# Seven more idle products on TensorE, at two places of a gated cross-attention block

### Which function is being tuned?

```python
def reference(x, ctx_2048, g_xattn, g_ffn, w_gate, w_up, w_down):
    x = x + jnp.tanh(g_xattn[0]) * xattn(_layernorm(x), ctx_2048)
    x = x + jnp.tanh(g_ffn[0]) * ffn(_layernorm(x), w_gate, w_up, w_down)
    return x

# xattn: both operands rounded to fp8 codes, in blocks of 128 (x) and 128x128 (context)
#   einsum('emk,enk->emn', quant_dequant_act_1x128(x), quant_dequant_weight_128x128(w))
# ffn:
def h_bitlinear(x, w):
    xq = act_quant(fwht(x))      # Hadamard rotation, then 8 bits per token
    wq = weight_quant(w)         # round(w / mean|w|), clipped to -1, 0, 1
    return jnp.einsum('bsh,oh->bso', xq, wq)
# ffn(h) = h_bitlinear(silu(h_bitlinear(h, w_gate)) * h_bitlinear(h, w_up), w_down)
```

### What was edited?

Two calls of `keep_warm` are added to the TensorE program: three idle products between the turning of x's first tile and the first attention product, and four between the second rotation and the turning of the first codes. Everything else stays.

```diff
             keep_warm(4)
             transpose_x(0)
+            keep_warm(3)
             attend(0, 0)
             attend(0, 1)
             transpose_x(1)
...
             rotate_high(1)
             rotate_low(1)
+            keep_warm(4)
             transpose_codes(0)
             w_spread(1)
             gate(3)
```

### Where does the old version spend its time?

One profiled execution on the slowest core, in us unless ns is written; L12 is line 12 of the kernel. 1 busy time (PEld: TensorE's weight loads), 2 busy tenths in 40 slices (PEclk: granted clock), 3 DMA queues, 4 the chain that ended last, 5 costly groups with the idle time before them and its releaser, 6 DMA issues.

```text
span 85.6 us, 1200 instructions; the slowest of 8 cores (82.5 to 85.6 us)
## 1 busy us (share of the span) xinstructions
PE 66.5 (78%) x334; PEld 44.0 (51%) x334; DVE 68.2 (80%) x153; ACT 67.9 (79%) x110; POOL 48.9 (57%) x69
## 2 busy tenths in 40 slices
PE   0000879839999979849999999999899696998940
PEld 0000859623575447533645698754657475446930
DVE  1049989999954889899948999899999998888740
ACT  1696587999851999999299989999699999978200
POOL 4002799899951998993040003938999929943000
PEclk9999999999999999995699999999999999999999
DMA  0979999999999999999995000000000000000033
GB/s 0 305 186 301 314 295 322 325 364 352 345 314 329 333 360 348 352 325 333 371 325 195 0 0 0 0 0 0 8 0 0 0 0 0 0 0 4 16 111 126
DMA packets 3465, 14.89 MB, mean 174 GB/s; under 512 B 386, under 2 KB 1154, under 8 KB 1922
## 3 DMA queue, kind: packets, MB, share of 16 engines
q1 hardware_dynamic: 3312, 14.75, 51.8%
q10 hardware_dynamic: 146, 0.07, 0.3%
HBM read 14.29 MB, written 0.52 MB: 173 GB/s over the span
## 4 chain that ended last, share of the span: by engine, by line
PE 45%; ACT 20%; DVE 16%; issue 7%; DMA 4%; POOL 3%; DVEq 0%; ACTq 0%
ACT ternary L473 12%; PE bank L1162 11%; PE bank L1206 11%; PE bank L1273 8%; DMA x_sb<-own_dram 4%; PE bank L1133 4%; POOL ctx_sb L372 3%; PE bank L1238 2%; PE bank L1245 2%; DVE cam L703 2%; ACT hi L559 2%; PE bank L1151 2%; DVE lo L867 2%; ACT x_c L501 2%; DVE cols L758 2%
## 5 line engine op out<-in xcount | busy, mean ns | idle before, releaser
L473 ACT ACTIVATE ternary<-raw 128x2048 bf16<-128x2048 f32 (+1 forms) x12 | 19.4, 1620 | 0.3 <-DMA raw<-w_gate_dram 0.3
L1206 PE MATMUL bank<-ternary,xqT 128*128 128x512 bf16 x64 | 16.8, 407 | 0.1
L390 POOL TENSOR_SCALAR ternary<-ternary 128x2048 bf16<-128x2048 int16 (+1 forms) x6 | 10.9, 1817 | 6.8 <-DVE ternary L796 4.7
L478 ACT ACTIVATE ternary<-raw,cols 128x2048 int16<-128x2048 f32 (+1 forms) x7 | 11.5, 1637 | 2.8 <-DVE cols L788 2.8
L1162 PE MATMUL bank<-ctx_sb,stage 128*128 128x512 f32 x16 | 9.8, 750 | 1.3 <-POOL ctx_sb L372 1.3
L385 POOL TENSOR_SCALAR ternary<-raw,cols 128x2048 int16<-128x2048 f32 x4 | 8.4, 2098 | 2.8 <-DVE cols L788 2.8
L1206 PEld LDWEIGHTS bank<-ternary,xqT 128*128 128x128 bf16 x64 | 6.1, 102 | 7.1 <-issue 1.4
L1273 PE MATMUL bank<-ternary,raw 128*128 128x256 bf16 (+1 forms) x48 | 7.8, 308 | 0.8 <-ACT raw L573 0.8
L417 POOL TENSOR_TENSOR raw<-raw 128x512 f32<-128x512 f32 x4 | 6.9, 1741 | 1.8 <-DVE raw L889 1.8
L1114 PE MATMUL bank<-ident,cam 128*128 128x128 f32 x2 | 0.9, 462 | 8.9 <-DVE cam L703 8.8
L372 POOL TENSOR_SCALAR ctx_sb<-ctx_sb,cols 128x128 f32<-128x128 f32 x16 | 7.4, 484 | 0.2 <-DVE ctx_sb L748 0.2
(11 more groups left out here) (128 smaller groups left out, 163.4 us busy)
## 6 DMA issues: line engine op xcount, KB each, us to landing
raw<-w_gate_dram SPq DMA_DIRECT2D x4, 1024.0 KB, 13.4
raw<-w_up_dram SPq DMA_DIRECT2D x4, 1024.0 KB, 23.4
raw<-w_down_dram SPq DMA_DIRECT2D x4, 1024.0 KB, 32.4
ctx_sb<-own_dram SPq DMA_DIRECT2D x4, 256.0 KB, 6.0
x_sb<-own_dram SPq DMA_DIRECT2D x2, 256.0 KB, 3.3
out_dram<-x_sb SPq DMA_DIRECT2D x4, 128.0 KB, 2.1
ident<-identity_dram ACTq DMA_DIRECT2D x1, 64.0 KB, 3.4
had<-hadamard_dram SPq DMA_DIRECT2D x1, 64.0 KB, 6.7
```

The costliest lines, as they stand in the source:

```text
L390: pool.tensor_scalar(piece(ternary, m, i), piece(quotient, m, i), 1.0, -1.0, ALU.min, ALU.max).then_inc(ternary_done[m][i], 1)
L473: act.activation(share(ternary, m, i), share(raw, m, i), ACT.Abs, accum_out=wpart[:, SHARES * m + i:SHARES * m + i + 1]).then_inc(summed[" ...
L478: act.activation(piece(quotient, m, i), piece(raw, m, i), ACT.Copy, scale=winv[:, m:m + 1]).then_inc(rounded["scalar"][m], 1)
L1206: last = pe.matmul(dst[:, :], xqT[:, k, P * t:P * (t + 1)], ternary[:, m, at:at + D], start=(k == 0), stop=(k == KB - 1))
```

### What were the times without the change?

| | |
|---|---|
| time, median of 3 runs | 87.71 us (87.28 to 87.97) |
| profiled execution | 87.45 us |
| its span on the slowest core (core 2) | 85.6 us |
| spans of the cores 0 to 7 | 83.4, 83.1, 85.6, 82.5, 83.0, 82.5, 82.6, 84.0 us |
| mean granted TensorE clock | 0.98 on cores 2 and 7, 1.00 on the others |
| TensorE products busy | 66.5 us (78%) |
| VectorE, ScalarE, GpSimd busy | 68.2, 67.9, 48.9 us |
| DMA | 14.89 MB, busy until about 45 us |

### What was predicted before the run?

Where the change acts, the prediction took one chain over all engines (GpSimd, TensorE, then VectorE and ScalarE) as the bound. It summed 87.7 - 1.3 (attention) - 1.3 (gate dip) = 85.1 us, range 83.7 to 87.3.

### Did it help?

Run time went down by 2.8%.

| | before | after |
|---|---|---|
| time, median | 87.74 us (87.28 to 87.97, 4 runs) | 85.27 us (84.92 to 85.35, 4 runs) |
| ratio, 95% interval | | 0.9717 (0.9669 to 0.9765) |
| profiled execution | 87.45 us | 85.35 us |
| span of the slowest core | 85.6 us | 83.5 us |
| spans of all cores | 82.5 to 85.6 us | 83.1 to 83.5 us |

The kernel became 2.5 us faster (87.74 - 85.27). In some executions the cores of one die run slower, whatever the kernel; the ratios and the counts of cores in this text leave such executions out, the medians do not.

What follows compares the result with a forecast made beforehand.

Steps and rivals of the forecast that it cites:

- two equal terms of 1.3 us: Attention stage, full pace sooner: 1.3 us; gate products on core 2, clock dip avoided: 1.3 us; both subtracted from 87.7 us.
- The dip at the gate products: Gate products on core 2: filling the 1.05 us wait counters a clock fall costing about 2 us, counted as 1.3 us.
- The attention stage: Behind the first turning: TensorE at full pace sooner, tile 1's products start near 25.2 not 26.71; 1.3 of 1.5 us kept.
- the 4 to 5 us of unbroken work: TensorE in the attention stage: full pace comes only after some 4 to 5 us unbroken; without the hole, before 22.
- Every transfer has landed when needed: Behind the attention products: no engine waits for a load, so 1.3 us of the 1.5 us gain reaches the end.
- The idle products cost nothing: Both TensorE waits: three end at about 19.1, when attention could start; four take about 0.9 us of 1.05 us, delaying nothing.

### Why was the prediction right, and which of its terms was not?

The main cause of the gain: before, TensorE stood idle for 1.05 us ahead of the first 8-bit codes, and on some core the granted clock then fell to its lower level (0.50 of 2.4 GHz, 1.2 GHz) for some microseconds, so that the gate products behind took 1.7 us longer; the time is that of the slowest core. Counted over the whole kernel, such a fall stood on 91 of 160 cores, and on at least one core in each of 20 executions. The smaller cause lies in the attention stage, where TensorE came late to full pace or lost it again in a hole of 1.3 to 1.5 us. With idle products in both holes the clock fell on 0 of 32 cores, and the slowest span fell from 85.6 to 83.5 us, the time from 87.74 to 85.27 us (ratio 0.9717, 0.9669 to 0.9765).

- **The time: right, in part by luck.** 85.1 us was forecast in a range of 83.7 to 87.3, and 85.27 us was measured. The sum had two equal terms of 1.3 us; alone, the two groups measured 0.65 and 1.7 us. The two differences nearly cancel.
- **The dip at the gate products, counted as 1.3 us of its 2 us: the cause right, the term probably too small.** With the four idle products ahead of the first codes alone, the kernel took 0.9811 (0.971 to 0.9911) of its time, 1.7 us less (0.8 to 2.6 us, which holds the 1.3 us), and no core of the profiled execution dipped between 38 and 42 us. With those four left out and the other three kept, five of eight cores of the profiled execution dipped between 37 and 44 us. One dip costs 1.7 us on its core: 3.85 us from the first gate product to the third group, against 2.18 us. I had taken off 0.7 us because a short hole remains and another core might dip instead. In the four executions of the kernel with both groups no core did.
- **The place matters, not the activity: shown.** The same four products put some 5 us earlier, beside the hole, left a wait of 1.31 us ahead of the codes and a dip on 9 of 24 cores; with one product instead of four it was 6 of 24. Both kernels took more than 0.98 of the time of before in the middle of their intervals (0.9848 and 0.9864), where the kernel with both holes filled took 0.9717. The page "TensorE: Matmul & The Clock Gate" of the Trainium skill, in its part on the clock gate, says that "the default state is throttled, and activity releases the throttle", and that the gate knows only a half and a full rate; the windows in the middle of a dip read 0.50 and those outside 1.00, and eight records of the same idle product took 2.06 us at first and 1.05 us later, so the trace agrees.
- **The attention stage, counted as 1.3 us: oversized.** The three idle products alone gave a ratio of 0.9926 (0.9862 to 0.9989), 0.65 us (0.1 to 1.2 us). On the late core the stage gained what was said: tile 1's products started 9.55 us after the first turning and not 11.0 us (both core 2). Most cores had less to gain, as they had taken 9.6 to 10.1 us before. The way there was only in part the one forecast: on cores 2, 3 and 6 TensorE was at full pace already when the idle products began (six records in 0.83 us), and they kept it there. Nor is the 4 to 5 us of unbroken work, after which the prediction had full pace come, a fixed figure: in the kernel before, behind the same hole of 1.34 us, it came near 22 us on core 4 and near 25 us on core 2, some 3 and 6 us after the first attention record.
- **"Every transfer has landed when needed": wrong.** This is the step that failed. With only the first group in place, ScalarE waited up to 0.82 us for a quarter of w_up, ahead of the first codes. In the kernel with both groups it waited up to 0.42 us there (core 6), and on cores 0, 1 and 6 the chain of waits goes back to the load of w_up, before on core 1 alone. In its attention stage ScalarE waited for a quarter of w_gate, 1.48 us on core 0 and 1.12 us on core 7, where no core of the kernel before waited more than 0.51 us. I had read the slack of one core, the latest, where w_up had landed before it was needed; a core that is not late stands close behind the loads.
- **The idle products cost nothing: right.** The first group ended 0.2 to 0.9 us ahead of the first attention product on six cores and just in time on cores 4 and 5, where this product began 3.4 us after the turning, as before. The second ended 0.16 us or more ahead of the first codes on every core.

What stays open: why some cores of the kernel before, with much the same holes, reached full pace at 22 us and others at 25 us, or kept the clock at the gate products where others lost it. The cores run the same program with a small shift in time. The Trainium skill, in the same part of the page "TensorE: Matmul & The Clock Gate", says that the moment of the change varies from run to run for the same kernel; the spread of the cores here (9.6 to 11.0 us for the attention stage) fits that.

### What carries over to other kernels?

Where the metric is the slowest of several cores, read the clock and the span of every core first: a dip that only one or two cores in eight show in a profile can be in every execution's time. Idle products paid here where they filled, in the hole itself and nearly in full, a hole on TensorE that another engine's work dictates; with them beside it, or a quarter of them in it, each execution still had a core with a dip. The gain of holes filled on the way to one common end is not known from one of them: the first alone gave 0.7%, the second alone 1.9%, both 2.8%, and what then sets the time is the next thing on the way: here, on three cores, the load of w_up, and on the slowest core the landing of x and GpSimd's rescaling of the context; all eight end within 0.4 us of each other.

### What did the hardware show that I had not expected?

- Holes far shorter than the stretch behind them cost the clock: after waits of 1.69 and 0.77 us with 1.12 us of product records between, the granted clock of one core was low from 20.5 to 27.3 us, and its attention stage took 12.1 us in place of 9.6 us. This was the kernel with the four products ahead of the codes alone. The Trainium skill describes the like on "TensorE: Matmul & The Clock Gate", in its section on a second failure mode, where short idle times between groups of products make the clock go up and down; this core agrees, with a clock of 1.00, then 0.50, then 1.00.
- The granted clock in the windows reads 1.00 from the start of the span, also where TensorE works at half pace: on core 2 of the kernel before, four attention records take 3.97 us with the clock at 1.00, and eight take 3.68 us later. Up to the first rise, only the durations of equal products tell the pace; a fall after it is shown by both.
